# A four-layer conditioned sequence kernel: the setup loads in four quarters, matmuls in idle time, and another order of stages

### What does this kernel compute?

```python
def _L0(x, ada_emb, ...):          # low-rank adapter; its weights come from the condition
    h = gelu(_layernorm(ada_emb) @ W1 + b1)
    w = h @ W2 + b2                # 16 x 8192: the factors of all batches
    a1, bb1, a2, bb2 = split(w, 4)
    y = gelu((x @ a1) @ bb1^T)
    return (y @ a2) @ bb2^T + x

def _L1(v, q, adj, ...):           # graph attention to the first 20 tokens, two directions
    self_feat = concat(v, q where the row of v is not zero) @ W_self.T + b_self
    output = self_feat + sum over d of gat_attention(self_feat, adj or its transpose, Wq[d], Wk[d], Wout[d])
    return v + relu(output)

def _L2(x, c, ...):                # transformer block, modulated by the condition
    sh, sc, g, sh2, sc2, g2 = split(silu(c) @ Wc + bc, 6)
    x = x + g * (softmax_attention(modulate(_ln(x), sh, sc)) @ Wo + bo)
    return x + g2 * (gelu(modulate(_ln(x), sh2, sc2) @ W1 + b1) @ W2 + b2)

def _L3(x, emb, gate, ...):        # linear attention, modulated by the condition
    q = softmax over the channels of a head; k = softmax over the tokens; y = q (k^T v)
    h = silu(layer_norm(y) * (1 + scale) + shift) @ out_W + out_b
    return x + gate * h
```

### What does the change do?

All four quarters of W2 get a buffer of their own (two lie where the second half of W comes to lie later), and are loaded in one go, behind the condition and the first small weights; the first x, the first part of W and the rest follow. The products for the modulations take the form of a fifth quarter and run in the first phase (steps M). New steps K do matmuls whose result nobody reads, 4 or 8 of 128 by 256 columns in bf16 each; they are run in the phases with one batch alone, all 25 of them, whatever their names. The order of the stages is another on all five engines, in every phase. Counting semaphores of the setup become named steps (Once), and a wait for the query's part of the parameters is split from the rest (parq).

```diff
 ORDER = {
     "PE": '''
-        F:low1 A:v F:low2 L:n2 F:low3 F:low4 L:n2b F:sum F:self L:lq F:gq0 A:m0 A:m1 F:gk A:m2 A:m3 A:m4 A:x0 A:m5
-        A:m6 F:gq1 A:m7 L:lk A:x1 A:e0 A:e1 F:gv A:e2 A:e3 A:p0 A:e4 A:e5 A:p1 F:s0 A:e6 A:e7 L:lv A:p2 A:p3 L:lkt
-        A:ot F:s1 A:yt L:lqt A:wo F:t0 A:n1 L:lc F:t1 L:ly A:n1b F:pv A:h0 A:h1 L:n3b F:n0 A:h2 A:h3 L:lo F:n0b A:w2a
-        F:q F:k A:w2b
+        K:b_low2 K:b_n2 A:v F:low1 L:n2 K:b_low3 K:b_low4 F:low2 K:b_n2b F:low3 K:b_self F:low4 F:sum F:self L:n2b
+        L:lq K:b_lq F:gq0 A:m0 A:m1 F:gk A:m2 A:m3 A:m4 A:x0 A:m5 A:m6 F:gq1 A:m7 L:lk A:x1 A:e0 F:gv A:e1 A:e2
+        K:b_gq0 F:s0 A:e3 A:p0 M:mod A:e4 K:b_lk K:b_gv A:e5 A:p1 L:lv A:e6 A:e7 A:p2 K:b_s0 A:p3 A:ot F:s1 L:lkt A:yt
+        K:b_lv A:wo F:t0 L:lqt K:b_lkt A:n1 M:modT L:lc K:b_s1 F:t1 L:ly A:n1b K:b_lqt K:b_t0 F:pv A:h0 A:h1 K:b_lc
+        K:b_t1 F:n0 K:b_ly L:n3b K:b_pv K:b_n3b K:b_n0 A:h2 A:h3 L:lo F:n0b K:b_lo K:b_n0b A:w2a F:q A:w2b F:k K:b_q
     '''.split(),
     "DVE": '''
-        A:cq A:rk F:low1 A:v A:ck L:n2 F:low3 L:n2b F:low4 F:sum F:self L:lq F:gq0 A:m0 A:m1 A:m2 A:m3 A:m4 A:x0 A:m5
-        A:m6 A:m7 F:gk A:x1 L:lk F:gq1 F:gv G:adj F:s0 L:lv F:r0 L:ls A:ot F:s1 A:wo F:r1 A:n1 L:lc A:n1b L:ly L:n3b
-        F:pv F:n0 L:tanh F:n0b F:q L:lo F:rq F:k A:w2b
+        A:cq A:rk F:low1 A:v A:ck F:low3 F:low4 L:n2 L:n2b F:sum F:self L:lq A:m0 F:gq0 A:m1 A:m2 A:m3 A:m4 A:x0 A:m5
+        A:m6 F:gk A:m7 F:gq1 A:x1 F:gv L:lk G:adj F:s0 L:lv L:ls F:r0 A:ot F:s1 A:wo F:r1 A:n1 L:lc A:n1b L:ly L:n3b
+        M:mod F:pv L:tanh F:n0 F:n0b L:lo F:q A:w2b F:rq F:k
     '''.split(),
     "ACT": '''
-        A:rk F:low2 A:exp L:n2 L:n2b L:lq A:e0 A:e1 A:e2 A:e3 L:lk A:e4 A:p1 A:e5 A:e6 A:e7 F:s0 A:p3 L:lkt A:yt F:s1
-        L:lqt F:t0 A:n1 F:t1 A:n1b L:ly A:gelu A:h0 L:n3b L:tanh A:exp F:n0 A:gelu A:h1 A:h2 A:h3 F:n0b F:q F:rq F:k
+        A:rk F:low2 A:exp L:n2 L:n2b L:lq A:e0 A:e1 A:e2 A:e3 L:lk A:e4 A:p1 A:e5 A:e6 A:e7 M:mod F:s0 A:p3 A:yt L:lkt
+        F:s1 L:lqt F:t0 A:n1 F:t1 A:n1b L:ly A:gelu A:h0 L:n3b L:tanh A:h1 A:exp F:n0 A:gelu A:h2 F:n0b A:h3 F:q F:rq
+        F:k
     '''.split(),
     "POOL": '''
-        F:low F:parf G:r0 A:para A:xb1 L:parl A:xb2 G:r1 L:xb3
+        A:para F:low F:parq A:xb1 G:r0 A:xb2 G:r1 F:parf L:parl L:xb3
     '''.split(),
     "SP": '''
-        A:stack A:neg0 N:x A:neg1 L:store N:adj
+        A:stack A:neg0 A:neg1 L:store N:x N:adj
     '''.split(),
 }
...
+BUSY = {"low2": 4, "low3": 4, "low4": 4, "self": 4, "gq0": 4, "gv": 4, "s0": 4, "s1": 4, "t0": 4, "t1": 4, "pv": 4,
+        "n0": 4, "n0b": 4, "q": 4, "n2": 8, "n2b": 8, "lq": 8, "lk": 8, "lv": 8, "lkt": 8, "lqt": 8, "lc": 8, "ly":
+        8, "n3b": 8, "lo": 8}
...
         def phase(order, stages, a, lin, first, following):
-            parts = {"A": a, "L": lin, "F": first, "G": first, "N": following}
+            alone = first if a is None and lin is None else None
+            parts = {"A": a, "L": lin, "F": first, "G": first, "N": following, "M": alone,
+                     "K": first if a is None and lin is None else lin if a is None and first is None else None}
...
         def _(sp):
-            sp.dma_start(V[:, :], v_in).then_inc(ld_small, 16)
-            sp.dma_start(ct[:, :], cond_in).then_inc(ld_small, 16)
-            sp.dma_start(R[:, :], r_in.to_broadcast([P, R_TOTAL])).then_inc(ld_small, 16)
-            sp.dma_start(start_w[:, 0:4096], s_in[:, 0:4096]).then_inc(ld_start, 16)
-            sp.dma_start(sw_f, s_in[:, 4096:]).then_inc(ld_start, 16)
-            sp.wait_ge(const_done, N_CONST)
+            sp.dma_start(ct[:, :], cond_in).then_inc(ld_cond, 16)
+            sp.dma_start(V[:, :], v_in).then_inc(ld_vec, 16)
+            sp.dma_start(start_w, s_in[:, 0:2 * C * D]).then_inc(ld_start, 16)
+            for p in range(4):
+                sp.dma_start(low_w[p], low_in[p]).then_inc(ld_low[p], 16)
+            sp.dma_start(x[:, :, :], x_in[0:1].rearrange("o p c t -> p (o c) t")).then_inc(ld_x, 16)
+            sp.dma_start(W[:, 0:second], w_in[:, 0:second]).then_inc(ld_w[0], 16)
+            sp.dma_start(R[:, :], r_in.to_broadcast([P, R_TOTAL])).then_inc(ld_row, 16)
+            sp.wait_ge(*const.at("ones"))
             sp.dma_start(ones_d.rearrange("a (p n) -> (a p) n", n=2 * H * T // P), ones_b[:, :]).then_inc(ones_out, 16)
-            for p in range(4):
-                if p >= 2:
-                    sp.wait_ge(pre_pe, PART_DONE[p - 2])
-                sp.dma_start(low_w[p % 2], low_in[p]).then_inc(ld_low[p % 2], 16)
+            sp.wait_ge(*pre_pe.at("low0"))
+            sp.dma_start(adj, adj_in[0:1].rearrange("o (t p) n -> p (o t) n", p=P)).then_inc(ld_adj, 16)
+            sp.dma_start(mod_w, s_in[:, 2 * C * D:].rearrange("p (c n) -> p c n", c=C)).then_inc(ld_mod, 16)
             sp.wait_ge(ones_out, 16)
+            sp.wait_ge(*pre_pe.at("low1"))
+            sp.dma_start(stack[KS:KM, 1, :, :].rearrange("p h t -> p (h t)"), ones_d).then_inc(ones_in, 16)
+            sp.wait_ge(*pre_pe.at("low3"))
+            sp.dma_start(W[:, second:], w_in[:, second:]).then_inc(ld_w[1], 16)
...
+            bits = ident[:, :].bitcast(BF16)
+
+            def busy(name):
+                def step(it, s):
+                    for _ in range(BUSY.get(name, 0)):
+                        mm(SS[:, 1, 0:2 * P], bits[:, 0:P], bits)
+                return step
```

More of the change, by code:

```diff
@@ L124, in begin, with __init__, inc, at @@
         engine.sem_inc(self.sem, 2 * len(self.names))
+class Once:
+    def __init__(self, sem, names):
+        self.sem, self.names = sem, names.split()
+        self.next = 0
+    def inc(self, name):
+        assert self.names[self.next] == name, (name, self.names[self.next])
+        self.next += 1
+        return self.sem, 1
+    def at(self, name):
+        return self.sem, self.names.index(name) + 1
 def build(nc, x_in, cond_in, adj_in, w_in, v_in, r_in, s_in, low_in, out):
@@ L251, in build @@
         ones_d = nc.dram_tensor("ones_d", [2, H * T], BF16, kind="Internal").ap()
[L254 to L263, removed]
+        second = W_COLS["q2"][0]
+        start_w = big_a[:, 4:8, :].rearrange("p a t -> p (a t)")
+        selfq_w, h_w = [start_w[:, lo:lo + n].rearrange("p (a n) -> p a n", a=C)
+                        for lo, n in (S_COLS["selfq"], S_COLS["w1"])]
+        mod_w = probs[:, :, :, :].rearrange("p a b t -> p (a b t)").rearrange("p (c n) -> p c n", c=C)
+        low_w = [flat.rearrange("p (c n) -> p c n", c=C) for flat in (
+            graph[:, :], stack[:, :, :, :].rearrange("p k h t -> p (k h t)").bitcast(F32),
+            W[:, second:second + 4096], W[:, second + 4096:second + 8192])]
         ct = sb("ct", [B, D])
@@ L267, in build @@
         hT = sb("hT", [P, C, 32])
-        wsb = big_a[:, 0:2, :].rearrange("p a t -> p (a t)")
-        sil = sb("sil", [P, C * B])
-        sil2 = sb("sil2", [P, C * B])
+        wsb = [big_a[:, 2 * i:2 * i + 2, :].rearrange("p a t -> p (a t)") for i in range(2)]
+        sil = sb("sil", [P, C, 32])
+        sil2 = sb("sil2", [P, C, B])
         e1 = sb("e1", [P, 2 * C, B])
-        ld_small = sem("ld_small")
+        ld_cond = sem("ld_cond")
+        ld_vec = sem("ld_vec")
+        ld_row = sem("ld_row")
         ld_start = sem("ld_start")
-        ld_low = [sem(f"ld_low{i}") for i in range(2)]
-        ld_w = sem("ld_w")
+        ld_low = [sem(f"ld_low{i}") for i in range(4)]
+        ld_mod = sem("ld_mod")
+        ld_w = [sem(f"ld_w{i}") for i in range(2)]
         ld_x = sem("ld_x")
@@ L323, in build, with begun @@
         dve_lin = progress("dve_lin", "q mx d mk nk eb v sm ri rk ctx y s out")
-        N_CONST = 7 + 4
-        PART_DONE, PART_STORED = (4, 6, 9, 11), (10, 11, 22, 23)
-        PRE_DVE = 23
+        pre_pe = Once(sem("pre_pe"), "cond h query " + " ".join(f"low{p} turn{p}" for p in range(5)))
+        pre_act = Once(sem("pre_act"), "ln rstd sil h " + " ".join(f"low{p}" for p in range(5)))
+        pre_dve = Once(sem("pre_dve"), "stat mv ct c0 c1 s1 s2 sil query gate bout low0 low1 low2 low3 "
+                       "mod mod2 emb scale scale2 g0 g1 g2 g3 g4 g5 e1 e2 a0 b0 a1 b1")
         block = ctx.enter_context(nc.Block())
+        def begun(it, s):
+            return isinstance(it, int) and it == 0 and s == 0
         def each(name, stage, n):
@@ L377, in load_adj @@
             def load_adj(it, s):
-                if isinstance(it, int) and it == 0 and s == 0:
-                    sp.wait_ge(pre_dve, PRE_DVE)
-                    sp.dma_start(stack[KS:KM, 1, :, :].rearrange("p h t -> p (h t)"), ones_d).then_inc(ones_in, 16)
+                if begun(it, s):
+                    return
                 sp.wait_ge(*dve_adj.prev(s, it, "adjw"))
@@ L433, in _ @@
                 p.begin(pool)
[L435 to L446, removed]
@@ L455, in _ @@
[L455 to L461, removed]
+            pool.memset(eps_c[:, :], EPS).then_inc(*const.inc("eps"))
```

(205 more changed lines are left out.)

107 lines of the change are left out of this document (26 added, 81 removed).

### What does the profiler show before the change?

One profiled execution on the slowest core, in us unless ns is written; L12 is line 12 of the kernel. 1 busy time (PEld: TensorE's weight loads), 2 busy tenths in 40 slices (PEclk: granted clock), 3 DMA queues, 4 the chain that ended last, 5 costly groups with the idle time before them and its releaser, 6 DMA issues.

```text
span 1342.3 us, 18968 instructions
## 1 busy us (share of the span) xinstructions
PE 1172.7 (87%) x7490; PEld 896.2 (67%) x7490; DVE 867.4 (65%) x1744; ACT 551.0 (41%) x916; POOL 110.8 (8%) x196
## 2 busy tenths in 40 slices
PE   5747889999999999999998989899998989898775
PEld 3435567767686767767686767767686767766463
DVE  1255768495867768585958678585858678684522
ACT  1011535445352625445353526345353516344342
POOL 1000101000010101010010101010010101010000
PEclk9678999999898999989998989989898989998885
DMA  8503030301203030402203030302103040302100
GB/s 339 215 13 73 20 71 10 86 16 47 54 12 89 1 96 6 92 10 61 40 30 72 1 101 1 93 9 71 31 30 72 1 101 1 92 2 65 15 9 8
DMA packets 49069, 72.42 MB, mean 54 GB/s; under 512 B 8258, under 2 KB 37586, under 8 KB 48082
## 3 DMA queue, kind: packets, MB, share of 16 engines
q1 hardware_dynamic: 48692, 65.18, 18.8%
q10 hardware_dynamic: 288, 6.03, 1.1%
HBM read 54.12 MB, written 16.79 MB: 53 GB/s over the span
## 4 chain that ended last, share of the span: by engine, by line
PE 61%; DVE 21%; ACT 7%; DMA 4%; POOL 3%; issue 2%; SPq 2%; DVEq 0%; POOLq 0%; ACTq 0%
PE SS L525 17%; PE FB L525 16%; PE VB L525 13%; PE LB L525 8%; DVE mx_ L1254 5%; DVE x_ L1217 2%; SPq L394 2%; DMA x<-in_x 2%; POOL PR L511 2%; PE LB L551 1%; PE FB L688 1%; ACT probs L945 1%; DVE S L1174 1%; PE SS L551 1%; DVE S L1178 1%
## 5 line engine op out<-in xcount | busy, mean ns | idle before, releaser
L945 ACT ACTIVATE probs<-SS 128x1024 f32<-128x1024 f32 x128 | 124.5, 1029 | 216.3 <-PE SS L525 216.3
L525 PE MATMUL SS<-stack 98*128 98x256 bf16 (+1 forms) x1024 | 163.1, 298 | 28.9 <-DVE mx_ L1254 18.0
L1254 DVE TENSOR_REDUCE mx_<-SS 128x4 f32<-128x1024 f32 x128 | 149.4, 1213 | 25.1 <-PE SS L525 24.7
L525 PEld LDWEIGHTS SS<-stack 98*128 98x128 bf16 (+1 forms) x1024 | 97.5, 105 | 84.1 <-ACT probs L945 20.4
L525 PE MATMUL SS<-xm_a,W 128*128 128x256 f32 x512 | 117.4, 382 | 1.1 <-ACT xm_a L908 1.1
L525 PE MATMUL VB<-big_a,W 128*128 128x256 f32 x512 | 115.6, 379 | 0.0
L525 PE MATMUL FB<-graph,W 128*128 128x256 f32 (+1 forms) x512 | 107.9, 361 | 1.9 <-DVE graph L1131 1.9
L525 PEld LDWEIGHTS SS<-xm_a,W 128*128 128x128 f32 x512 | 94.7, 190 | 18.7 <-issue 5.8
L525 PEld LDWEIGHTS VB<-big_a,W 128*128 128x128 f32 x512 | 96.1, 190 | 12.4
L511 POOL TENSOR_TENSOR PR<-PR,ri_f 128x640 f32<-128x640 f32 x32 | 40.7, 1271 | 771.0 <-DVE ri_f L1185 770.0
L525 PEld LDWEIGHTS FB<-graph,W 128*128 128x128 f32 x512 | 89.7, 217 | 14.0 <-DVE graph L1131 2.8
(11 more groups left out here) (219 smaller groups left out, 2101.8 us busy)
## 6 DMA issues: line engine op xcount, KB each, us to landing
stack<-scr SPq DMA_DIRECT2D x256, 64.0 KB, 3.1
scr<-part SPq DMA_DIRECT2D x96, 128.0 KB, 1.9
stack<-scr SPq DMA_DIRECT2D x64, 128.0 KB, 3.1
graph<-in_adj SPq DMA_DIRECT2D x16, 440.0 KB, 3.5
graph<-in_low SPq DMA_DIRECT2D x2, 2048.0 KB, 9.2
stack<-in_low SPq DMA_DIRECT2D x2, 2048.0 KB, 14.6
W<-in_w ACTq DMA_DIRECT2D x1, 4096.0 KB, 24.6
x<-in_x SPq DMA_DIRECT2D x16, 256.0 KB, 2.7
```

Of the source, the lines that this page charges most:

```text
L525: return pe.matmul(out_, lhsT, rhs, start=start, stop=stop)
L945: act.activation(probs[:, u % 4, :, :].rearrange("p a t -> p (a t)"), SS[:, u % 2, :], ACT.Exp)\
L1254: dve.tensor_reduce(mx2[:, :, 2 * u:2 * u + 2].rearrange("p t k -> p k t"), SS[:, u % 2, :].rearrange("p (k t n) -> p k t n", k=2, t=TT), ...
```

### What were the times without the change?

| | before |
|---|---|
| time, median of 3 runs | 1346.29 us (1345.34 to 1346.85) |
| the profiled execution's own time | 1344.01 us |
| its span | 1342.3 us |
| TensorE (PE) busy | 1172.7 us, 87% |
| VectorE (DVE) busy | 867.4 us, 65% |
| ScalarE (ACT) busy | 551.0 us, 41% |
| GpSimd (POOL) busy | 110.8 us, 8% |
| granted TensorE clock, mean | 0.923 of full speed |
| share of TensorE in the chain that ended last | 61% |

### What happened to the run time?

The edit cost 0.85% of the run time.

| | before | changed |
|---|---|---|
| time, median of 4 runs each | 1345.92 us (1345.34 to 1346.85) | 1358.6 us (1356.9 to 1359.87) |
| ratio to before | | 1.0085, 95% interval 1.0071 to 1.0099 |
| span of the profiled execution | 1342.3 us | 1356.0 us |
| TensorE busy | 1172.7 us, 87% | 1194.2 us, 88% |
| mean granted clock | 0.923 | 0.935 |

The change made the kernel 12.7 us slower, although its first batch starts earlier, its end is shorter and the mean clock is higher.

The account below looks back on a forecast made before the run. It took the loop as bound by TensorE and the two ends by chains through all engines: 1346 - 20 (setup) - 12 (idle-time products) + 8 (order) = 1322 us, between 1294 and 1356.

Parts of the forecast that it names:

- Setup: Start of the kernel: all four quarters and x queued at once, first batch starts near 32 us, 20 us saved.
- Idle-time products: Phases with one batch alone: unread products in waits keep the clock up, 6 us saved at each end, 12 us.
- The new order: 14 full phases: v's and n2b's waits ease, but low2, low3, low4, sum stand bare; 0.5 us a phase lost, 8 us.
- the bare waits: Full phases: waits like low4's, 9.8 us for 13, come two or three times more; lq stands right behind n2b.
- its other side: Bare waits, with those around p3, ot, wo, cost 3 us in 14 phases, 42 us against 32 saved: 1356 us; slower 0.29.

Follow-up runs that it names:

- either single stretch: Changed kernel with one stretch back in the old order: low1 to lq on TensorE and VectorE, 1357.8 us; or the attention's stretch up to n1 on TensorE and ScalarE, 1360.3 us.

### Why was the prediction wrong?

The forecast was 1322 us; the kernel went from 1345.92 us to 1358.6 us. The main cause of the slowdown is the new order of the stages in the phases with two or three batches. With the lists of before in those phases, and all the rest of the change kept, the kernel took 1312.2 us: the order costs 46.4 us, and everything else in the change gains about 34 us. The larger part shows from n1 (the layer-norm before the MLP of layer 2) round to lq (the first product of layer 3): with that half put back on TensorE, VectorE and ScalarE, and GpSimd's copy para (the parameters of the second part) moved behind low, the kernel took 1319.1 us, 39.5 us less than the changed one. The other half put back gave 19.6 us, so the halves do not add.

- **Setup, forecast 20 us: right.** The product on the first x starts at 32.85 us and not at 51.70 us, 18.8 us earlier, and as forecast its last step is the work behind the last quarter (GpSimd's copies of the factors, until 32.37 us). That all four quarters and x could come at the rate of before was read rightly: 431 GB/s before, 434 GB/s changed.
- **Idle-time products, forecast 12 us on the two ends: right.** Without them the kernel took 14.7 us more, of which the profiled executions put about 12.8 us at the two ends, and the clock where one batch is alone was 0.50 and not 1.00 (70 to 80 us).
- **The new order, forecast as 0.5 us lost in each of 14 phases, 8 us (the product is 7): this step failed.** Take as a mark VectorE's statistics in stage n0, which each of the 16 batches passes once: between the first and the last mark lie 15 phases, and they took 48.3 us more, 3.2 us a phase. With the old lists put back they took 1116.2 us, against 1115.6 us before the change. The prediction had named the bare waits (of low3, low4, sum and lq, products that now stand with no other batch's work between) and, as its other side, 3 us a phase and 1356 us; that is close to what happened, in part by luck, since over a third of the longer phase is not waiting but slower products. It then took a sixth of this as likely, without a row that would have paid for the difference: the only gains it named, v's wait for x4, the output of layer 2 (4.0 us), and n2b's (10.2 us), were 14 us in the loop and did vanish, while the new waits of lq, sum, low3, ot and p3 alone are 50.8 us. In a settled phase TensorE is idle 7.6 us and not 5.4 us.
- **What the prediction did not see is that the stages hold each other across engines.** On VectorE w2b (which makes x4) now stands ahead of k (the keys of layer 2), which takes away v's wait for x4 and makes k late. With the stretch from low1 to lq put back alone, low1, ahead of v again, waited for k, 13.8 us in 13 phases, and the time stayed at 1357.8 us. With the whole stretch from n1 to lq put back, low1 waited for GpSimd's copies, 34.3 us, behind a copy that waits for x4, and the time stayed at 1356.6 us. Only with that copy moved too came the gain. So what a single bare wait costs is not shown: taking some away only brought others.
- **Nor did it count the clock in the loop.** TensorE was at half clock for 126 us between 200 and 1220 us, against 92 us before. Eight products of gq1 (a query product of layer 1), 2.00 us before, took 3.15 us in the phase looked at. In settled phases TensorE's own busy time for the same number of products went from 69.6 to 70.9 us, 1.3 of the 3.5 us that such a phase is longer.

What stays open: a phase in mid-run settled at 75.1 us in three kernels and at 78.5 us in four. Within each group the parts differ a little and the sum does not: at 78.5 us TensorE is idle 7.6 us and busy 70.9 us in the changed kernel and without the idle-time products, and idle 7.3 us and busy 71.2 us with either single stretch put back. So the length of a phase does not follow its waits alone. In these seven kernels the half clock goes with the length (92 to 97 us against 126 to 133 us), but it need not: with the half from n1 to lq put back and para still first, phases took 76.4 to 79.6 us with 85 us at half clock, and there the longer idle time, 8.6 us a phase, accounts for it. No run changed the clock alone, and whether it makes a phase settle at its length or follows from it is not shown.

### What carries over to other kernels?

When one list per engine interleaves several batches, judge an order by what stands behind each wait: a dependent pair with nothing of another batch between shows as a wait in every phase, here of up to 0.7 to 1.1 us. Do not test an order by moving one stretch on one or two engines: what it gains can go into a wait that another engine's list now sets, as with the copy on GpSimd that was worth 37.5 us in one of the orders. And time a change of setup apart from a change of order: here 34 us of gain were hidden behind 46 us of loss.

### What did the runs show of the hardware?

Products that nobody reads, 4 or 8 at a time in the waits of a single batch, kept TensorE at 2.4 GHz for most of the time in which it ran at 1.2 GHz without them: in the first 120 us of the span its clock's record has 14 us at half clock with them and 58 us without, and they paid 14.7 us net. In the loop, four waits of 0.3 to 0.8 us in a row stood ahead of half clock; the changed kernel, by stretches over low2, low3, low4 and sum (PE, PEld, DVE, ACT, POOL; clock, DMA share, GB/s):

```profile
624.00:627.00 3.00, 2.03 (x22) 0.92 (x23) 2.70 (x6) 1.31 (x3) 0.00 (x0) 1.00 0.48 135
627.00:630.00 3.00, 1.66 (x14) 0.75 (x15) 1.53 (x4) 1.20 (x1) 0.00 (x0) 1.00 0.78 209
630.00:633.00 3.00, 3.00 (x9) 2.37 (x8) 2.34 (x8) 0.50 (x2) 0.00 (x0) 0.50 0.79 159
```

In the first two TensorE is busy for 2.03 and 1.66 of 3 us at full clock; in the third it is busy throughout and has half clock. That these waits are its cause is not shown: with this stretch alone put back three of the four were gone, low1 waited up to 1.1 us in their place, and a settled phase still had its 10.2 us at half clock. And the loop's phase settled at one of two lengths, 75.1 or 78.5 us, in seven of the nine kernels, whose lists differ in many places (the other two took 75.6 and 78.0 us by turns, and 76.4 to 79.6 us); putting one stretch back at a time moved the waits about and left the 78.5 us as it was.
